# Reordered loads, a first block kept on chip, fewer router passes and half pages of experts in a two-layer block

## The edit

The eight raw weight loads of the opening come ahead of the constants, and ScalarE runs a tiny activation early. The first block's transposed x1 is made directly in the tiles that the shared expert reads; for later blocks each quarter of them is loaded once its last reader is done, and at three block borders attention pieces are kept between. The router has high and low weights side by side in one stationary tile, so 8 passes a block instead of 12. Four of the 39 pages (8, 17, 26, 35) are run as one subtile: VectorE sorts pages with at most 128 rows to these places, and the x rows are fetched through an index on GpSimd's queue. Final normalisations go in groups of eight chunks and end four parts sooner; those of the last block follow each chunk's down projection and are stored without accumulation. Lists of places that change by swaps or small shifts, and renamed buffers, are left out here.

```diff
-RWW = (KT - 1) * R + P
+RWW = KT * R
+RWPAD = P - 2 * R
 
 GT = 256
 NG = (2 * NB * TOK + E * (GT - 1)) // GT
 SUB = GT // P
-NJ = NG * SUB
+SHORT = (8, 17, 26, 35)
+SUBS = [1 if g in SHORT else SUB for g in range(NG)]
+GROUP = [g for g in range(NG) for s in range(SUBS[g])]
+PART = [s for g in range(NG) for s in range(SUBS[g])]
+FULLS = [sum(n == SUB for n in SUBS[:g]) for g in range(NG + 1)]
+NJ = len(GROUP)
...
-FINALS_FROM = 4
+FINALS_FROM, FINALS_TO = 4, 4
+LAST = (NB - 1) * NC
+FINAL_GROUPS = [range(q, min(q + 2 * NC, LAST)) for q in range(0, LAST, 2 * NC)] + [range(q, q + 2) for q in range(LAST, NCH, 2)]
...
+BETWEEN_BLOCKS = 16
...
-    "W": (4, 4.1, 6.05, 7.05, 11.45, 11.01, 13.45, 14.45, 15.45, 16.45, 17.45, 18.3, 23.15, 23.3, 23.45, 23.6,),
-    "ws": (4, 4.1, 6.05, 7.05, 11.45, 11.01, 13.45, 14.45, 15.45, 16.45, 17.45, 18.3, 23.15, 23.3, 23.45, 23.6,),
+    "W": (3.2, 3.3, 7.3, 8.3, 11.01, 11.45, 13.45, 14.45, 15.45, 16.45, 17.45, 18.3, 23.15, 23.3, 23.45, 23.6,),
+    "ws": (8.4, 8.41, 8.42, 8.43, 11.01, 11.45, 13.45, 14.45, 15.45, 16.45, 17.45, 18.3, 23.15, 23.3, 23.45, 23.6,),
...
+        if a == 0 and kind == "xto":
+            continue
...
-        first.insert(0, ("xti", f))
+        if f:
+            first.insert(0, ("xti", f))
...
-        if j - 1 + XG < NJ:
-            out += [("xg", j - 1 + XG)]
+        if j >= 3 and j - 3 + XG < NJ:
+            out += [("xg", j - 3 + XG)]
     for n in ((2, 3) if s == 0 else (1, 2)):
         split("WG" if s == 0 else "WD", n)
+    if live and SUBS[g] == 1:
+        for n in range(DT):
+            split("WD", n)
...
+                if filled and filled % (3 * NT) == 0 and since < BETWEEN_BLOCKS:
+                    break
+                since = 0
...
+            stage = 3 * (n - INTERLEAVED) + i - 10
+            if 0 <= stage < 6:
+                seq += [("SP", stage)]
...
+    for i, group in enumerate(FINAL_GROUPS):
+        if group[0] >= LAST:
+            break
+        for q in group:
+            loads = [("fl", n) for n in range(LEAD + 1)] if q == 0 else [("fl", q + LEAD)] if q + LEAD < NCH else []
+            queue += [loads + [("FA", q)]]
+        queue += [[("FR", i)]] + [final_chunk(q) for q in group]
+    queue[-1] += [("fx", c) for c in range(NC)]
...
-        upto = max(0, (i - FINALS_FROM + 1) * len(queue) // (len(parts) - FINALS_FROM))
+        upto = max(0, (i - FINALS_FROM + 1) * len(queue) // (len(parts) - FINALS_FROM - FINALS_TO))
...
-    seq += [("FR", NB - 1)]
-    for c in range(NC):
-        seq += final_chunk(NC * (NB - 1) + c)
+    for i, group in enumerate(FINAL_GROUPS):
+        if group[0] >= LAST:
+            seq += [("FA", q) for q in group] + [("FR", i)]
+    for q in range(LAST, NCH):
+        seq += [("FX", q), ("FY", q), ("fz", q)]
...
+            elif kind == "xg":
+                j, = args
+                if j >= XG:
+                    pool.wait_ge(*added(j - XG))
+                pool.indirect_dma_start(
+                    out=xg[:, j % XG, :], out_offset=None, in_=xs_d[:, :],
...
-                sp.wait_ge(xt_out, 16 * 2 * (f + 1))
-                if f:
-                    sp.wait_ge(p_piece, done("P", "UP", f * NT - 1))
+                sp.wait_ge(xt_out, 32 * f)
                 for k in range(KT):
+                    if k < KT - 1:
+                        sp.wait_ge(xt_used, (f - 1) * (KT - 1) + k + 1)
+                    else:
+                        sp.wait_ge(p_piece, done("P", "UP", f * NT - 1))
                     for i, dst in ((0, xt_hi), (1, xt_lo)):
...
+            elif kind == "fz":
+                q, = args
+                sp.wait_ge(v_piece, done("V", "FY", q))
+                sp.dma_start(out=out_d[q], in_=fsh[:, q, :]).then_inc(last_stored, 16)
...
+        def x1T(a):
+
+            return (xs_hi, xs_lo) if a else (xt_hi, xt_lo)
...
-                    ks = slice(k * R, k * R + P)
-                    mm = three(pe, b, rw_hi[:, ks], rw_lo[:, ks], xs_hi[:, k, :], xs_lo[:, k, :],
-                               k == 0, k == KT - 1)
+                    both = rw[:, k * 2 * R:k * 2 * R + P]
+                    pe.matmul(b, both, x1T(a)[0][:, k, :], start=k == 0, stop=False)
+                    mm = pe.matmul(b, both, x1T(a)[1][:, k, :], start=False, stop=k == KT - 1)
...
+                    if part and t == NT - 1 and k < KT - 1:
+                        mm.then_inc(xt_used, 1)
...
+                    if n == NF - 1 and c < NC - 1:
+                        mm.then_inc(last_down, 1)
...
+        def dve_short_pages(ve, stage):
+
+            gidx = route[:, R_GIDX:R_GIDX + NG]
+            pcol = route[:, R_PCOL:R_PCOL + 1]
+            flat = v[:, :, :].rearrange("p c d -> p (c d)")
+            wide_ = flat[:, 0:NG * NG].rearrange("p (a b) -> p a b", b=NG)
+            half, after, taken, full_at, code, at_page, at_owner, page = (
+                flat[:, NG * NG + i * NG:NG * NG + (i + 1) * NG] for i in range(8))
+            picked = xin[:, :, :].rearrange("p c d -> p (c d)")[:, 0:NG * NG].rearrange("p (a b) -> p a b", b=NG)
+            few, last_page = away, fresh
+
+            def over(t):
+                return t.unsqueeze(1).to_broadcast([P, NG, NG])
+
+            def down(t):
+                return t.unsqueeze(2).to_broadcast([P, NG, NG])
+
+            if stage == 0:
+                ve.wait_ge(v_piece, done("V", "PG", NB - 1))
+                ve.tensor_scalar(page, gidx, 1.0 / GT, None, ALU.mult)
+                ve.tensor_scalar(last_page[:, :], had_end[:, :], -float(GT), None, ALU.add)
+                ve.tensor_scalar(later[:, :], gidx, total[:, 0:1], None, ALU.is_ge)
+                chain(ve, ve.tensor_tensor(few[:, :], cnt[:, :], had[:, :], ALU.subtract))
+                chain(ve, ve.tensor_scalar(few[:, :], few[:, :], -float(P), None, ALU.is_le))
+                chain(ve, ve.tensor_tensor(past[:, :, :], gidx.unsqueeze(2).to_broadcast([P, NG, E]),
+                                           last_page[:, :].unsqueeze(1).to_broadcast([P, NG, E]), ALU.is_equal))
+                chain(ve, ve.tensor_tensor(past[:, :, :], past[:, :, :], few[:, :].unsqueeze(1).to_broadcast([P, NG, E]),
+                                           ALU.mult))
+                chain(ve, ve.tensor_reduce(half.unsqueeze(2), past[:, :, :], AX.X, ALU.add))
+                op = ve.tensor_tensor(half, half, later[:, :], ALU.add)
+            else:
+                ve.wait_ge(v_piece, done("V", "SP", stage - 1))
+            if stage == 1:
+                chain(ve, ve.tensor_tensor(wide_, over(gidx), down(gidx), ALU.is_gt))
+                op = ve.tensor_tensor(wide_, wide_, over(half), ALU.mult)
+            elif stage == 2:
+                chain(ve, ve.tensor_reduce(after.unsqueeze(2), wide_, AX.X, ALU.add))
+                chain(ve, ve.tensor_scalar(taken, after, float(len(SHORT)), None, ALU.is_lt))
+                chain(ve, ve.tensor_tensor(taken, taken, half, ALU.mult))
+                chain(ve, ve.tensor_tensor(full_at, after, half, ALU.add))
+                chain(ve, ve.tensor_scalar(full_at, full_at, float(len(SHORT)), -float(len(SHORT)), ALU.min, ALU.add))
+                chain(ve, ve.tensor_tensor(full_at, full_at, page, ALU.add))
+                chain(ve, ve.tensor_scalar(code, after, -1.0, float(NG - 1), ALU.mult, ALU.add))
+                chain(ve, ve.tensor_tensor(code, code, full_at, ALU.subtract))
+                chain(ve, ve.tensor_tensor(code, code, taken, ALU.mult))
+                op = ve.tensor_tensor(code, code, full_at, ALU.add)
+            elif stage == 3:
+                place = route[:, R_CODE:R_CODE + NG]
+                chain(ve, ve.tensor_tensor(wide_, over(code), down(place), ALU.is_equal))
+                op = ve.tensor_tensor(picked, wide_, over(gidx), ALU.mult)
+            elif stage == 4:
+                chain(ve, ve.tensor_reduce(at_page.unsqueeze(2), picked, AX.X, ALU.add))
+                op = ve.tensor_tensor(picked, wide_, over(owner[:, :]), ALU.mult)
+            elif stage == 5:
+                for i in range(SUB):
+                    ve.tensor_scalar(xidx[:, :, i], at_page, pcol, float(i * P), ALU.add, ALU.add)
+                chain(ve, ve.tensor_reduce(at_owner.unsqueeze(2), picked, AX.X, ALU.add))
+                op = ve.scalar_tensor_tensor(out=widx[:, :], in0=at_owner, scalar=float(P),
+                                             in1=pcol.to_broadcast([P, NG]), op0=ALU.mult, op1=ALU.add)
+            op.then_inc(v_piece, 1)
...
-                if b >= BEFORE:
-                    ve.wait_ge(p_piece, done("P", "DN", NF - 1))
+                if i >= LAST:
+                    c = i - LAST
+                    if c < NC - 1:
+                        ve.wait_ge(last_down, c + 1)
+                    else:
+                        ve.wait_ge(p_piece, done("P", "DN", NF - 1))
                     chain(ve, ve.scalar_tensor_tensor(out=fsh[:, i, :], in0=acc[:, c, :], scalar=sig[:, i:i + 1],
```

(118 more changed lines are left out.)

82 lines of the change are left out of this document (33 added, 49 removed), and 10 rows, old and new, of tables (OPENING, PARTS).

## What the kernel has to compute

```python
x = x + layernorm(attention(layernorm(x), w_qkv, b_qkv, w_out, b_out))   # x (4, 1024, 512)
x = x + layernorm(moe(layernorm(x), ...))
# attention: 16 heads of 32, linear attention in chunks of 128 with a decaying state per head
inter = (q * decay_q) @ S;  scores = (q @ k.T) * dmask;  intra = scores @ v
S = lam_c * S + (k * decay_k).T @ v
# moe: a shared expert (width 1408) and the 2 best of 8 experts (width 352)
shared = (silu(x @ sh_gate.T) * (x @ sh_up.T)) @ sh_down.T
probs = softmax(x @ router.T);  top_v, top_i = top_k(probs, 2);  top_v /= top_v.sum()
for e in range(8):
    gate, up = split(x @ gate_up[e].T);  out += (silu(gate) * up @ down[e].T) * combine[:, e]
out += sigmoid(x @ shared_gate.T) * shared
```

## Where the time went without the edit

| what | value |
|---|---|
| measured, median of 3 runs | 2128.61 us |
| the profiled execution | 2129.86 us, its span 2128.1 us |
| TensorE (PE) busy | 1966.2 us, 92% |
| VectorE (DVE) busy | 1203.5 us, 57% |
| ScalarE (ACT) busy | 969.1 us, 46% |
| GpSimd (POOL) busy | 371.6 us, 17% |
| DMA traffic | 394.53 MB, mean 185 GB/s |
| chain that ended last | PE 58%, DVE 5%, issue 3%, DMA 2% |

### Profiler output for the unedited kernel

One profiled execution on the slowest core, in us unless ns is written; L12 is line 12 of the kernel. 1 busy time (PEld: TensorE's weight loads), 2 busy tenths in 40 slices (PEclk: granted clock), 3 DMA queues, 4 the chain that ended last, 5 costly groups with the idle time before them and its releaser, 6 DMA issues.

```text
span 2128.1 us, 28704 instructions
## 1 busy us (share of the span) xinstructions
PE 1966.2 (92%) x10192; PEld 1593.7 (75%) x10192; DVE 1203.5 (57%) x2878; ACT 969.1 (46%) x1942; POOL 371.6 (17%) x380
## 2 busy tenths in 40 slices
PE   6787999999989998999999999999999999999994
PEld 4465677777767776767777767777999999999873
DVE  3554664674655573564574546444666666666474
ACT  4332443443443443443344334244666666666452
POOL 1301002001001001101001000201333344333131
PEclk9988999999999999999999999999999999999997
DMA  6976336436246336326435334735888989998595
GB/s 240 377 273 208 99 112 202 162 112 218 97 140 209 115 112 219 132 90 212 154 118 199 107 122 134 252 116 206 238 244 243 245 244 245 247 247 239 141 252 95
DMA packets 145149, 394.53 MB, mean 185 GB/s; under 512 B 17168, under 2 KB 17328, under 8 KB 137840
## 3 DMA queue, kind: packets, MB, share of 16 engines
q0 software_dynamic: 45792, 189.60, 30.8%
q1 hardware_dynamic: 98784, 203.02, 29.5%
q10 hardware_dynamic: 432, 0.07, 0.0%
HBM read 283.96 MB, written 108.67 MB: 185 GB/s over the span
## 4 chain that ended last, share of the span: by engine, by line
PE 58%; DVE 5%; issue 3%; DMA 2%; ACT 1%; POOL 1%; SPq 0%; POOLq 0%; ACTq 0%; DVEq 0%
PE banks L678 17%; PE banks L680 17%; PE banks L679 16%; PE banks L741 2%; PE banks L855 2%; PE banks L861 1%; DMA xT_lo<-xt_scratch 1%; POOL out L594 1%; PE banks L755 1%; PE banks L748 1%; PE banks L761 1%; DVE pair_stats L1062 1%; PE banks L707 0%; DVE probsT L1124 0%; DVE ffn_gate_up_lo L1259 0%
## 5 line engine op out<-in xcount | busy, mean ns | idle before, releaser
L678 PE MATMUL banks<-xT_hi,ffn_gate_up_hi 128*128 128x512 f32 x704 | 303.3, 431 | 28.7 <-DMA xT_lo<-xt_scratch 19.7
L680 PE MATMUL banks<-xT_hi,ffn_gate_up_lo 128*128 128x512 f32 x704 | 282.3, 401 | 0.0
L679 PE MATMUL banks<-xT_lo,ffn_gate_up_hi 128*128 128x512 f32 x704 | 281.1, 399 | 0.0
L678 PE MATMUL banks<-moe_gu_hi,moe_xT_hi 128*128 128x352 f32 x624 | 215.2, 345 | 3.0 <-DVE moe_xT_lo L1283 3.0
L933 ACT COPY q_one_head<-qT 32x128 f32<-32x128 f32 x512 | 151.1, 295 | 118.6 <-PE banks L741 113.2
L680 PE MATMUL banks<-moe_gu_hi,moe_xT_lo 128*128 128x352 f32 x624 | 201.1, 322 | 0.0
L679 PE MATMUL banks<-moe_gu_lo,moe_xT_hi 128*128 128x352 f32 x624 | 200.2, 321 | 0.0
L678 PEld LDWEIGHTS banks<-xT_hi,ffn_gate_up_hi 128*128 128x128 f32 x704 | 136.1, 193 | 79.4 <-issue 21.7
L1276 DVE TENSOR_TENSOR moe_gu_lo<-moe_gu_raw,moe_gu_hi 128x704 fp32r<-128x704 f32 x156 | 135.0, 886 | 99.3 <-ACT moe_gu_hi L990 96.9
L586 POOL DMA_INDIRECT ffn_out<-moe_y,moe_x x78 | 125.3, 1606 | 279.5 <-ACT moe_y L1016 268.4
L679 PEld LDWEIGHTS banks<-xT_lo,ffn_gate_up_hi 128*128 128x128 f32 x704 | 136.8, 194 | 32.5 <-issue 7.4
(11 more groups left out here) (238 smaller groups left out, 4384.9 us busy)
## 6 DMA issues: line engine op xcount, KB each, us to landing
ffn_w_raw<-w_ffn SPq DMA_DIRECT2D x176, 384.0 KB
att_w_hi<-att_w_split SPq DMA_DIRECT2D x112, 256.0 KB, 3.7
att_w_lo<-att_w_split SPq DMA_DIRECT2D x112, 256.0 KB, 4.4
x_normed_by_expert<-x_normed POOLq DMA_DIRECT2D x26, 771.0 KB, 16.1
moe_x<-x_normed_by_expert SPq DMA_DIRECT2D x78, 257.0 KB
x_in<-x SPq DMA_DIRECT2D x32, 256.0 KB, 4.9
x<-x SPq DMA_DIRECT2D x32, 256.0 KB, 5.6
out<-x POOLq DMA_DIRECT2D x32, 256.0 KB, 2.7
```

What stands on the lines that cost most here:

```text
L678: pe.matmul(out_ap, l_hi, r_hi, start=start, stop=False)
L679: pe.matmul(out_ap, l_hi, r_lo, start=False, stop=False)
L680: return pe.matmul(out_ap, l_lo, r_hi, start=False, stop=stop)
```

## Timing with the edit

Faster: a run takes 2.6% less time than it did.

After the change the kernel takes 2072.14 us, the median of 4 runs (2070.12 to 2075.65), against 2128.38 us before on the same chip: a ratio of 0.9736, 95% interval 0.9721 to 0.9751, or 56 us less.

A forecast was written before the change was run, and what follows sets the result against it. The prediction took TensorE to bound the kernel across the middle and the expert stage. It summed 23 + 7 + 10 + 4 + 11 - 2 = 53 us saved, giving 2076 us, range 2060 to 2092.

The forecast's parts named there:

- Half pages: Expert stage: four subtiles fewer save 26.8 us, less 4 us taken back for stalls on weights: 23 us.
- The strongest way to end slower: Expert stage: ordered waits in GpSimd's queue stretch all 74 subtiles by 0.9 us, 67 us, about 2143 us; slower given 0.03.
- Router: Middle: 32 passes fewer over eight blocks at 0.209 us each save 6.7 us.
- Waits for the transposed x1: Middle: of 19.7 us in 14 waits, the first block's goes and others load chunk by chunk earlier; 10 us saved.
- Opening: Start: of 16.7 us waiting for normalised x, 4 us saved from constants sharing the DMA and a table load.
- The end: Last stage: overlapped statistics and plain stores save about 8 us, earlier finals 3 us of a 5.4 us wait.
- Page sort: Before the experts: added wide VectorE work, perhaps 2 us of it seen in the time.

## Review

### Why the prediction was right, and which steps were wrong

The forecast of 2076 us against 2072.14 us was right in its total and direction, though the total owes part of that to luck. The kernel got faster because TensorE, which set the pace, got 192 matmuls fewer and waited less: its busy time fell by 41.6 us and its idle time by 16.6 us, together the 58.2 us between the spans (2128.1 and 2069.9 us). At their usual spacing, 0.167 us in the experts and 0.209 us in the middle, the 192 matmuls are worth 33.5 us; the other 8 us of busy time are likely clock, whose mean granted value in the profiled executions rose from 0.975 to 0.981, an attribution that no run tried alone. No single part carries it: 32.8 us fell before the experts, 10.2 in the expert stage, 15.2 behind it. Errors of opposite sign nearly cancelled: the half pages gave about half of what was counted, and the stages before the experts and behind them gave more.

**Half pages (counted 23 us, gave about 11).** Four expert subtiles fewer were priced at 26.8 us, less 4 us for stalls on weights. The step that failed was the size of the stalls; they cost 15 to 17 us: 26.8 us for four subtiles, less 11.5 by the ratios or 10.2 by the stage. With all pages whole the kernel took 2087.33 us, 11.5 us more by the ratios, and the expert stage 528.1 us; with the half pages it took 516.6 us instead of the 500 that four subtiles of 6.7 us leave. The main cause is the single buffer for the raw down weights. A page's raw down weights can be asked for only when the last ones are split; at a half page that request goes out at 1552.0 us, and ScalarE, which wants them one subtile later, can cast them only at 1558.25. Its three casts in a row stand ahead of the cast of the hidden tile, and TensorE waits 2.2 us (2.9, 3.2 and 2.7 us at the other three, 11.0 us in all). After three of the four it then runs slow. At the first, the granted clock from 1560 to 1565 us was 0.67 on average, and matmuls of 512 columns stood 0.43 us apart instead of 0.23, the lower of the two levels, 1.2 GHz instead of 2.4. The Trainium skill, "TensorE: Matmul & The Clock Gate", section "What's actually happening", says that throttled is the default and activity releases the throttle; three of the four waits agree, while after the longest, 3.2 us, the clock stayed full. With a second buffer and the load issued one page earlier the stage took 504.3 us and the kernel 2061.73 us, 12.6 us less by the ratios, at a DMA share of 0.91. So it was when the load was issued, not the DMA rate. The stalls then add up: waits of 11.0 us and some 1.6 us of slow matmuls in each of three places (an estimate from their starts) make 15.8 us. The earlier load gave back the slow matmuls and 7.7 us of the waits; 3.3 us of waits stayed, because a half page's three casts stand in a row, where a whole page spreads them over its two subtiles.

**The strongest way to end slower: GpSimd's queue stretches every subtile (priced at 67 us).** It didn't: 78 subtiles with gathered rows took 528.1 us, with rows from SyncE's queue 526.8 us. GpSimd had been idle for most of the stage (124 of 310 us busy before).

**Router (32 passes fewer, counted 6.7 us).** With twelve passes a block put back, and the finals late, a change that acts only in the last stage, the first expert matmul came 6.6 us later. That agrees with 32 passes of 0.209 us, the mean spacing of TensorE's instructions in the middle, though equal code has drifted by up to 6.4 us there between kernels (1437.8 to 1444.2 us).

**Waits for the transposed x1 (counted 10 us).** Too small. The waits alone fell by 13.5 us, from 19.7 to 6.2. With the first block sent through memory again the first shared gate matmul came 6.3 us later; the kernel took 3.4 us more by the ratios, too little to be told from nothing by the times alone. And with whole loads in the later blocks and nothing kept between them it took 7.9 us more, of which 5.9 us are waits (12.1 against 6.2 us).

**Opening (constants behind x and an early activation, counted 4 us).** Right for the part named: with both put back the first transpose came at 15.6 us instead of 11.3, and the kernel took 3.4 us more, again within what the times leave open. But the router of the first block came 8.7 us earlier than before the change. In that run it still came 5.3 us earlier; this was not foreseen, and its cause is open. What is measured ahead of the experts (13.5 us of waits for x1, 6.6 for the router passes, 8.7 up to the first block's router) makes 28.8 of the 32.8 us; the other 4 us are not assigned.

**The end (statistics and plain stores counted 8 us, the earlier finals 3 us; it gave 8.7 + 6.5).** The 8 us were right in size and half wrong in reason. Overlapped statistics saved nothing: from the end of the last matmul to the last shift VectorE needs 9.0 us after (2055.7 to 2064.7) and needed 8.5 before (2105.9 to 2114.4), because the chain of small operations for the reciprocal root is now run twice, each time some 2.3 us. The stores gave it: 6.6 us from the last issue to the end, and 1.9 us between VectorE's last shift and that issue (4.7 us before, 2.8 us after). DMA issues in the last stretches before and after, by direction, issuing queue, count, KB each and median us to landing:

```profile
out<-fin_ffn_out POOLq DMA_DIRECT2D x24, 256.0 KB, 6.0
```

```profile
out<-fin_ffn_out SPq DMA_DIRECT2D x4, 256.0 KB, 2.2
```

From the last store's issue to the end it took 9.0 us before (2119.1 to 2128.1) and 2.4 us after (2067.5 to 2069.9). The Trainium skill, "DMA: Bandwidth & Descriptors", section "Rules for kernel authors", says that an accumulating DMA reads its destination and writes it later, which the longer landing fits; queues were busier before and the issuing engine was another, so these runs don't part the three. The earlier end of the other finals was counted at 3 us of the 6.5 us by which the stage ahead of it shrank; spread to the end again they cost only 1.4 us there. Before the change this stage had two waits of 2.1 and 5.0 us with slow matmuls after each (0.43 us apart); the longest afterwards is 1.8 us. Of the 6.5 us, 3.0 are waits of TensorE (10.1 before, 7.1 after) and 3.5 are busy time for the same matmuls (95.28 against 91.73 us) at a mean granted clock of 0.96 against 1.00. Which of the regrouped finals, the loads or the order removed what the late finals didn't bring back was not tried.

**Page sort (2 us of VectorE work added to the time).** Not seen: the stretch from the last router group to the first expert matmul, in which VectorE does it, is 1.8 us shorter than before.

### What to carry to other kernels

When a stage is made of steps that each prefetch for the next, a shorter step takes away time from its loads: compare the lead of every load (issue to first use) with its landing time before counting the saved arithmetic, above all where a raw buffer is single. An engine that takes its work in list order, as ScalarE does here with its three casts, passes such a delay on to work that doesn't need the load. And a forecast that comes out right in sum is worth taking apart by stages, since here a shortfall of some 12 us in one stage and surpluses in others nearly cancelled.

### What the runs showed of the hardware

The granted clock after a short wait doesn't go by the wait's length. TensorE had been at full speed (granted clock 1.00) before each of the four waits of the half pages; the one of 2.2 us was followed by down matmuls up to 0.43 us apart against 0.23, some 1.6 us on top of the wait, those of 2.9 and 2.7 us by slow ones from the fifth and fourth matmul on, and the longest, 3.2 us, by none. Here is the end of that wait, TensorE's timeline in the kernel after:

```profile
1798.84 0.50 PE L728 MATMUL banks<-moe_dn_hi,moe_hT_hi 128*128 128x512 f32 x1 [3.16 <-DVE moe_hT_lo L1402]
1799.17 0.39 PE L729 MATMUL banks<-moe_dn_lo,moe_hT_hi 128*128 128x512 f32 x1
1799.40 0.39 PE L730 MATMUL banks<-moe_dn_hi,moe_hT_lo 128*128 128x512 f32 x1
1799.63 0.39 PE L728 MATMUL banks<-moe_dn_hi,moe_hT_hi 128*128 128x512 f32 x1
```

With the down weights asked for a page earlier, TensorE was busy for 298.34 of 300 us while the 16 DMA engines stood at a share of 0.91 and 252 GB/s. Gathering 128 rows of 2 KB through an index on GpSimd's queue, 1.06 us of that engine per subtile, left the stage as long as plain loads did, within 1.3 us.
